# Sorted tokens without gaps, multiplied in 47 pieces, and rows of B issued a turn ahead of the scans

## What was changed

- The sorted tokens lie without gaps in 16 blocks of 128. A block and an expert that has tokens in it make a piece; there are at most 16 + 32 - 1 = 47, and 47 are always computed. A column of zeros and ones picks the piece's rows of the block. The zeroing of the buffer is gone.
- The weight of a token is multiplied into its normalized row before the scatter. VectorE builds the tables of the pieces, scales two pieces at a time in PSUM, and adds each to its block in SBUF; GpSimd scatters 16 blocks to the output.
- TensorE issues the rows of B for turn k + 1 in turn k, ahead of the sums, which now lag three turns instead of two; the mask's transpose goes to the end of the turn.
- Six of the eight pieces of delta go through PSUM, and ScalarE copies them to SBUF. ScalarE's queue loads the masks.

```diff
 # TensorE, in the turns
-                if k and k not in pool_turns:
-                    b_rows(k)
-                if 0 <= k - MASK_FROM < E:
-                    turn_mask(k - MASK_FROM, k % 4, 16 * ((k - MASK_FROM) // 4 + 1))
-                if k >= N and n == 2:
+                if k + 1 < TURNS and k + 1 not in pool_turns:
+                    b_rows(k + 1)
+                if k >= N and n == LAG:
                     pe.wait_ge(s_yT, g)
-                if k >= 2:
-                    sums(k - 2, (k - 2) % RING, first=(n == 2), last=(n == 1))
+                if k >= LAG:
+                    sums(k - LAG, (k - LAG) % RING, first=(n == LAG), last=(n == LAG - 1))
...
+                if 0 <= k - MASK_FROM < E:
+                    turn_mask(k - MASK_FROM, k % 4, 16 * ((k - MASK_FROM) // 4 + 1))
 # VectorE, delta and u
-                dve.scalar_tensor_tensor(delta[:, dh, cols], zb[:, m % 4, :], 0.0, soft[:, m % 4, :], ALU.max, ALU.add).then_inc(s_delta, 1)
+                to = delta[:, dh, cols] if m < 2 else delta_ps
+                dve.scalar_tensor_tensor(to, zb[:, m % 4, :], 0.0, soft[:, m % 4, :] if m < 2 else to, ALU.max, ALU.add).then_inc(s_delta, 1)
                 dve.wait_ge(s_delta, m + 1)
-                dve.tensor_tensor(u[:, dh, cols], delta[:, dh, cols], xnT[:, dh, cols], ALU.mult).then_inc(s_u, 1)
+                dve.tensor_tensor(u[:, dh, cols], to, xnT[:, dh, cols], ALU.mult).then_inc(s_u, 1)
 # VectorE, ahead of the masking of the weights
+            def tables():
+                then_next(dve.tensor_copy(off_i[:, :], base[:, :]))
+                then_next(dve.tensor_scalar(blk_i[:, :], off_i[:, :], P.bit_length() - 1, None, ALU.arith_shift_right))
...
+                then_next(dve.tensor_tensor(at_piece[:, :, :], vertex.unsqueeze(1).to_broadcast([P, PIECES, TB]),
+                                            cst[:, C_PIECE:C_PIECE + PIECES].unsqueeze(2).to_broadcast([P, PIECES, TB]), ALU.is_equal))
+                then_next(dve.tensor_reduce(of_piece, at_piece[:, :, :], AX.X, ALU.add))
...
+            tables()
 # VectorE, after the masking, in place of finish() for 16 quads
+            def scale_pair(p):
+                n = min(2, PIECES - 2 * p)
+                here = bank[:, 2 + p % 6, 0:n * D].rearrange("p (n d) -> p n d", d=D)
+                dve.wait_ge(s_mm, 2 * p + n)
+                dve.tensor_tensor(here, here, scale_bc[:, :].unsqueeze(1).to_broadcast([P, n, D]), ALU.mult).then_inc(s_scaled, 1)
+            def add_piece(i, b):
+                if i < TB:
+                    dve.wait_ge(s_xs[i], 16)
+                dve.wait_ge(s_scaled, i // 2 + 1)
+                if i:
+                    dve.wait_ge(s_acc, i)
+                acc = xs_sb[:, bass.ds(b, 1), SPAN:SPAN + D].rearrange("p b d -> p (b d)")
+                dve.scalar_tensor_tensor(acc, bank[:, 2 + i // 2 % 6, (i % 2) * D:(i % 2 + 1) * D], of_piece[:, i:i + 1], acc,
+                                         ALU.mult, ALU.add).then_inc(s_acc, 1)
...
+            for i in range(PIECES):
+                if i % 4 == 0:
+                    blocks = blocks_of(i)
+                add_piece(i, blocks[i % 4])
+                if i % 2 == 0 and i + 2 < PIECES:
+                    scale_pair(i // 2 + 1)
 # TensorE, the pieces
+            pe.wait_ge(s_wm, E // 8 - 1)
+            keep_clock(14, bank[:, 5, :])
+            pe.wait_ge(s_te, 1)
+            pe.wait_ge(s_wm, E // 8)
...
+            def multiply(i, e, b):
+                p = i // 2
+                if i < TB:
+                    pe.wait_ge(s_tsb, i + 1)
+                if p >= 6 and i % 2 == 0:
+                    pe.wait_ge(s_acc, 2 * (p - 6) + 2)
+                for part in range(4):
+                    mm = pe.matmul(bank[:, 2 + p % 6, (i % 2) * D:(i % 2 + 1) * D],
+                                   xsT[:, bass.ds(b, 1), part, :].rearrange("p b t -> p (b t)"),
+                                   wT[:, bass.ds(e, 1), part % 2, :].rearrange("p e o -> p (e o)"),
+                                   start=(part == 0), stop=(part == 3))
                 mm.then_inc(s_mm, 1)
 # GpSimd, the output
+            for b in range(TB):
+                last = PIECES if b == TB - 1 else pool.value_load(last_piece[0:1, b:b + 1], min_val=1, max_val=PIECES)
+                pool.wait_ge(s_xs[b], 16)
+                pool.wait_ge(s_acc, last)
+                here = xs_sb[:, b, :]
+                pool.indirect_dma_start(out_v, bass.IndirectOffsetOnAxis(ap=here[:, SPAN - 1:SPAN].bitcast(i32), axis=0),
+                                        here[:, SPAN:SPAN + D], None).then_inc(s_out, 16)
```

More of the change, by code:

```diff
@@ L14 @@
 LH = L // HC
-M = 64
 TILES = 64
[L17 to L21, removed]
+PIECES = TB + E - 1
+ROW = 2 * D + 1
 RING = 4
@@ L121, in selective_scan_then_routed_ternary_ffn @@
         upto = cand.rearrange("p t e -> p (t e)")
[L122 to L128, removed]
+        past = after[0:PIECES, 4 * TB * E:4 * TB * E + E]
+        at_piece = after[:, 4 * TB * E + E:4 * TB * E + E + PIECES * TB].rearrange("p (s t) -> p s t", t=TB)
+        AT = 4 * TB * E + E + PIECES * TB
+        vertex_0, vertex, of_piece = after[:, AT:AT + TB], after[:, AT + TB:AT + 2 * TB], after[:, AT + 2 * TB:AT + 2 * TB + PIECES]
+        xsT = xn[:, :, :].rearrange("p t d -> p (t d)").bitcast(fp16).rearrange("p (b q t) -> p b q t", b=TB, q=4)
         high_low = rows[:, :, 0:D].bitcast(fp16)
         x1 = rows[:, :, SPAN:SPAN + D]
-        top_w, token = rows[:, :, SPAN - 2], rows[:, :, SPAN - 1]
+        token = rows[:, :, SPAN - 1].bitcast(i32)
+        top_w = sb("top_w", [P, TB])
+        weighted = sb("weighted", [P, TB])
         mx = sb("mx", [P, TB])
@@ L137, in selective_scan_then_routed_ternary_ffn @@
         oh = spare[:, 0:TB * E // 2].bitcast(bf16).rearrange("p (t e) -> p t e", t=TB)
-        cnt, cnt_t, ntile, incl, base = (spare[:, TB * E // 2 + n * E:TB * E // 2 + (n + 1) * E] for n in range(5))
-        cnt, cnt_t = cnt.bitcast(i32), cnt_t.bitcast(i32)
+        off_i, blk_i, turn_at, incl, base = (spare[:, TB * E // 2 + n * E:TB * E // 2 + (n + 1) * E] for n in range(5))
+        off_i, blk_i = off_i.bitcast(i32), blk_i.bitcast(i32)
         pos_f = sb("pos_f", [P, TB])
         pos = sb("pos", [P, TB], i32)
[L142 to L146, removed]
+        te_f = route[0:PIECES, 0, L // 2:L // 2 + 1]
+        pieces = sb("pieces", [1, 2 * PIECES], i32)
+        last_piece = sb("last_piece", [1, TB], i32)
         bank = ctx.enter_context(nc.psum_tensor("bank", [P, 8, HC], fp32))
@@ L190, in selective_scan_then_routed_ternary_ffn @@
         s_delta = sem("delta_ready")
+        s_dsb = sem("delta_evacuated")
         s_u = sem("u_ready")
@@ L228, in selective_scan_then_routed_ternary_ffn @@
         s_pos = sem("positions_ready")
-        s_te = sem("tile_experts_ready")
+        s_te = sem("pieces_ready")
         s_scat = sem("scattered")
[L231 to L242, removed]
+        s_xs = [sem(f"sorted_block_loaded{b}") for b in range(TB)]
+        s_tps = sem("block_transposed")
+        s_tsb = sem("block_evacuated")
+        s_mm = sem("piece_multiplied")
+        s_scaled = sem("pieces_scaled")
+        s_acc = sem("piece_added")
+        s_out = sem("blocks_sent")
+        s_topw = sem("tokens_ready")
         x_v = x.rearrange("b (t p) d -> p b t d", p=P)
@@ L248, in selective_scan_then_routed_ternary_ffn @@
         PROMPT = 2
+        LAG = 3
         POOLED = TB - 4
@@ L279, in selective_scan_then_routed_ternary_ffn @@
         DELTA_AT = {2: 2, 5: 3, 12: 4, 14: 5, 16: 6, 18: 7}
+        COPY_AT = {k + 1: m for k, m in DELTA_AT.items()}
         PROJECT_AT = {7: 0, 9: 1}
@@ L446, in _ @@
                                         rows[:, t, :], None).then_inc(s_scat, 16)
[L450 to L458, removed]
+            pool.wait_ge(s_te, 1)
+            for b in range(TB):
+                last = PIECES if b == TB - 1 else pool.value_load(last_piece[0:1, b:b + 1], min_val=1, max_val=PIECES)
[4 more added lines that the diff above has]
+                                        here[:, SPAN:SPAN + D], None).then_inc(s_out, 16)
+            pool.wait_ge(s_out, 16 * TB)
         @block.scalar
@@ L496, in soft_part @@
                     act.wait_ge(s_delta, m - 3)
+                if m > 2:
+                    act.wait_ge(s_u, m)
                 act.activation(zb[:, m % 4, :], src, ACT.Identity, bias=bias)
@@ L501, in soft_part, with delta_out @@
                 act.wait_ge(s_exp, m + 1)
-                act.activation(soft[:, m % 4, :], soft[:, m % 4, :], ACT.Ln, bias=1.0).then_inc(s_soft, 1)
+                act.activation(soft[:, m % 4, :] if m < 2 else delta_ps, soft[:, m % 4, :], ACT.Ln, bias=1.0).then_inc(s_soft, 1)
+            def delta_out(m):
+                dh, c = m // 2 % DH, m % 2
+                cols = slice(m // 4 * L + c * HC, m // 4 * L + (c + 1) * HC)
+                act.wait_ge(s_u, m + 1)
```

(138 more changed lines are left out.)

113 lines of the change are left out of this document (45 added, 68 removed).

## The program it belongs to

```python
# layer 1, on xn = layernorm(x)
x_dbl = xn @ W_xproj.T                      # 64 for delta, 16 for B, 16 for C
delta = softplus(x_dbl[..., :64] @ W_dt.T + b_dt)
h = exp(delta * A) * h + delta * B * xn     # per feature and state, along 1024 tokens
y = sum_n(h * C) + D * xn
x = x + y
# layer 2, on xn = layernorm(x)
probs = softmax(xn @ router_w.T)            # 32 experts
e, w = argmax(probs), max(probs)
w_scaled = clip(round(weight / 0.5), -1, 1) * scale[:, None]
x = x + w * (xn @ (w_scaled * expert_masks[e]).T)
```

## The kernel as it stood

| | |
|---|---|
| median of 3 runs | 390.59 us (389.2 to 391.81) |
| the profiled execution's own time | 389.42 us |
| its span in the trace | 387.6 us |
| VectorE busy | 312.4 us (81%) |
| GpSimd busy | 273.5 us (71%) |
| TensorE busy | 259.4 us (67%) |
| ScalarE busy | 156.3 us (40%) |
| chain that ended last | VectorE 39%, TensorE 20%, DMA 16%, issue 15%, GpSimd 5% |
| moved by DMA | 79.32 MB |

### Profiler output for the unedited kernel

How to read it: one execution, slowest core, us unless ns; L and a number is a source line. 1 busy time by engine, 2 the same in 40 slices (tenths; PEclk the granted TensorE clock), 3 DMA queues, 4 the chain that set the end, 5 groups by cost and what they waited for, 6 DMA issues and landing times.

```text
span 387.6 us, 3839 instructions
## 1 busy us (share of the span) xinstructions
PE 259.4 (67%) x1188; PEld 142.5 (37%) x1188; DVE 312.4 (81%) x368; ACT 156.3 (40%) x210; POOL 273.5 (71%) x153
## 2 busy tenths in 40 slices
PE   0864997867777968579688858888791000899920
PEld 0531353321233633224354424444360000599910
DVE  2899999999998997777878795798889989185750
ACT  1477233380754535364334544132256130244500
POOL 0576887986867898686988686889724656067773
PEclk9985789995968999999999998899897555899975
DMA  7247999998973789867976957646000333988600
GB/s 256 78 122 227 282 293 291 304 305 267 315 195 142 252 255 272 248 223 222 274 272 232 285 170 224 235 162 223 32 1 0 137 149 150 327 275 284 190 19 0
DMA packets 36499, 79.32 MB, mean 205 GB/s; under 512 B 5043, under 2 KB 15805, under 8 KB 36480
## 3 DMA queue, kind: packets, MB, share of 16 engines
q1 hardware_dynamic: 32592, 72.07, 60.2%
q0 software_dynamic: 2816, 6.32, 4.3%
q10 hardware_dynamic: 1072, 0.70, 0.6%
HBM read 64.07 MB, written 17.09 MB: 209 GB/s over the span
## 4 chain that ended last, share of the span: by engine, by line
DVE 39%; PE 20%; DMA 16%; issue 15%; POOL 5%; ACT 3%; SPq 1%; POOLq 0%; DVEq 0%; ACTq 0%
PE bank L1013 11%; DMA mask_sb<-_L_ffn_expert_masks_dram 11%; DVE xs_sb L761 10%; DVE bank L756 8%; DMA out_dram<-cb,to_token 4%; DVE wT L885 3%; POOL out_dram L454 3%; DVE rows L729 2%; PE bank L981 2%; POOL xs_sb L403 2%; DMA x_sb<-in_L_attn_x_dram 2%; DVE st L781 1%; PE bank L1106 1%; DVE xn L691 1%; DVE rows L731 1%
## 5 line engine op out<-in xcount | busy, mean ns | idle before, releaser
L403 POOL TENSOR_TENSOR xs_sb<-xs_sb,cb 128x1024 f32<-128x1024 f32 x64 | 153.0, 2404 | 42.1 <-DVE xs_sb L761 28.5
L1013 PE MATMUL bank<-xs_sb,cst 128*128 128x512 f32 x256 | 139.5, 672 | 31.7 <-POOL xs_sb L403 23.7
L761 DVE TENSOR_TENSOR_SCAN xs_sb<-dA,bank 128x1024 f32<-128x1024 f32 x44 | 100.6, 2286 | 1.5
L1013 PEld LDWEIGHTS bank<-xs_sb,cst 128*128 128x128 f32 x256 | 49.4, 209 | 79.3 <-issue 35.5
L756 DVE TENSOR_TENSOR bank<-bank,rows 128x1024 f32<-128x1024 f32 x44 | 53.8, 1222 | 27.8 <-PE bank L981 27.4
L545 ACT ACTIVATE dA<-rows,a_neg 128x1024 f32<-128x1024 f32 x44 | 49.3, 1138 | 0.5 <-DVE rows L729 0.5
L545 ACT ACTIVATE bank<-rows,a_neg 128x1024 f32<-128x1024 f32 x20 | 22.3, 1117 | 66.0 <-DVE xs_sb L761 66.0
L454 POOL DMA_INDIRECT out_dram<-cb,to_token x32 | 31.8, 993 | 23.0 <-DVE cb L904 16.6
L395 POOL TENSOR_TENSOR xn<-xn,rows 128x1024 f32<-128x1024 f32 x16 | 39.0, 2436 | 5.5 <-DMA xn<-bc_rows 5.4
L533 ACT ACTIVATE wT<-bank 128x512 f16<-128x512 bf16 x32 | 19.0, 593 | 45.1 <-PE bank L997 45.1
L761 DVE TENSOR_TENSOR_SCAN xs_sb<-bank,xn 128x1024 f32<-128x1024 f32 x16 | 36.3, 2267 | 0.1
(11 more groups left out here) (137 smaller groups left out, 328.6 us busy)
## 6 DMA issues: line engine op xcount, KB each, us to landing
cb<-bc_rows SPq DMA_DIRECT2D x64, 512.0 KB, 4.8
sorted_tokens<-wT SPq DMA_DIRECT2D x32, 257.0 KB, 7.8
xn<-bc_rows SPq DMA_DIRECT2D x16, 512.0 KB, 6.8
mask_sb<-_L_ffn_expert_masks_dram SPq DMA_DIRECT2D x32, 256.0 KB, 5.2
xs_sb<-sorted_tokens SPq DMA_DIRECT2D x7, 1028.0 KB, 8.1
x_sb<-in_L_attn_x_dram SPq DMA_DIRECT2D x4, 512.0 KB, 7.6
mask_sb<-bc_rows SPq DMA_DIRECT2D x4, 512.0 KB, 5.2
xs_sb<-sorted_tokens SPq DMA_DIRECT2D x2, 514.0 KB, 4.2
```

What stands on the lines that cost most here:

```text
L403: pool.tensor_tensor(prod[:, j, :], h[:, j, :], cb[:, j, :], ALU.mult).then_inc(s_prod, 1)
L761: dve.tensor_tensor_scan(h[:, j, :], decays, bx, 0.0, ALU.mult, ALU.add).then_inc(s_scan, 1)
L1013: mm = pe.matmul(yacc[:, c * HC:(c + 1) * HC], ident, prod[:, j, c * HC:(c + 1) * HC], start=first, stop=last, skip_group_check=True)
```

## Timing with the edit

Change in run time: -5.1%.

The kernel now takes 368.8 us (median of 10 runs, 366.89 to 370.72), against 390.1 us before in the same session (10 runs): a ratio of 0.9489, 95% interval 0.9449 to 0.953. The span of the profiled execution went from 387.6 to 366.8 us.

A forecast was written before the change was run, and what follows sets the result against it. VectorE was taken to set the scans' pace, with GpSimd's products letting them end no earlier than about 240 us. 390.6 - 22 (scans) + 3 (tail) is about 371.5 us; predicted 371 us, 8 times in 10 between 359 and 384.

The forecast's parts named there:

- Rows of B a turn ahead remove VectorE's waits: In the scans: rows issued a turn ahead are there nearly always, ending VectorE's 27.4 us of idling for them.
- Delta and u read from PSUM take 0.7 us in place of 2.07: In the scans: six of eight delta-times-x products read PSUM, 0.7 us each instead of 2.07, about 8 us less on VectorE.
- Not all of this 35 us comes through: In the scans: GpSimd's 84 products (202 us) end scans no earlier than about 240 us, so 22 of 35 us gained.
- The tail costs 3 us more: After the scans: scalings and additions perhaps 48 us with waits and loads, tables 6 us, fewer scatters; net 3 us more.
- The way to the other side: Tail and scans: 0.6 us more on each of 47 additions (28 us), scans gain 15 us; about 404 us; slower 0.07.

## Review

### Why the prediction was right, and which terms were not

The time is 368.8 us; 371 us was forecast, 359 to 384 us as the range. The main cause of the gain is that VectorE, which sets the pace of the scans, lost its waits for TensorE's rows of B (27.8 us of idle before its products, 0.1 us after) and 15.0 us of work on delta and u (23.1 to 8.1 us): the scans end 39.9 us earlier. The multiplication of the 47 pieces, with its scalings and additions, gives 23.2 us of that back, mainly to register loads: with constants in their place the kernel took 349.2 us. Both were forecast in kind and both too small, by about as much.

- **Rows of B a turn ahead remove VectorE's waits.** Right in kind. With TensorE's old order alone put back, 20.3 us of the wait returned, the scans ended 18.1 us later and the kernel took 382.5 us.
- **Delta and u read from PSUM take 0.7 us in place of 2.07.** Right in kind, 0.692 us measured; the saving was put at 8 us and is 15.0. The forecast took the mean of all eight steps, two of which lie before GpSimd's products and were fast already (0.69 us in either kernel); the six in the scans took 2.52 us, and the step ahead of them, which makes delta, 1.33 us, now 0.67. With delta back in SBUF alone the kernel took 383.7 us. The trace has no counter for why the two SBUF inputs are slow beside GpSimd and one is not. The Trainium skill, SBUF — State Buffer, section Who interferes with whom, says that a VectorE instruction with two SBUF inputs contends with a GpSimd instruction that reads SBUF. The trace agrees: 0.69 us before GpSimd's products start, 2.52 us beside them, and 0.692 us beside them with one input in PSUM.
- **"Not all of this 35 us comes through", 22 us taken.** This step failed: 39.9 us came through. GpSimd's floor was placed nearly rightly (202 us of products from 34 us on make 236, put at about 240; the scans end at 242.0), but it was not taken as the forecast, only as a bound. Of the 42.7 us saved on VectorE 39.5 came through, with GpSimd busy for 39.3 and 40.0 of 40 us in the middle of the scans. A part was also unseen: before, TensorE waited 21.9 us for the masks of the experts, and by the order of its program the next rows of B lay behind that wait; the change loads them earlier. With order and delta both put back the scans still ended 10.7 us sooner than before, and VectorE's wait for the rows of B was 9.9 us shorter; the zeroing of the buffer, which was gone too, has no share in the first 110 us, where the engines' rows are alike. That these 10.7 us are the masks is read from the traces, not tried.
- **The tail costs 3 us more.** This step failed: it is 19.1 us. The terms that it states, a loop of 48 us in place of 30, 6 us for tables, and 2.5 and 4.8 us back for shorter arithmetic and overlap, come to 16.7 us; 3 us follow only if 16 scatters fewer give some 14 us back, a number that it doesn't state. The end behind the last addition gave back 6.6 us. Router, tables and masking, -1.3 us by those terms, became 2.5 us longer. In the loop the work on VectorE was right (39 us forecast, 38.9 measured), but waits and register loads were put at 9 us and are 21.3 (a loop of 60.2 us), the term that was furthest off. The loop before had such gaps too, 36.5 us for 30 us of work, which the sum put at nothing, so the loop grew by 23.7 us in place of 18. Before, a load of four registers from consecutive words took 0.34 us; with experts and blocks in alternate words it takes 0.96 to 0.99 us, and TensorE does two of them per four pieces in a row, at first in stops of 1.95 us in which it multiplies nothing. With the same values in two tables that begin at multiples of four words the loads took 0.33 us, the loop 44.0 us and the kernel 352.5 us; with constants and no loads 37.7 us and 349.2 us.
- **The way to the other side** (0.6 us more on each addition) was not far off: the loop's 21.3 us of gaps are 0.45 us for each of 47. It did not decide, since the scans gave 39.9 us and not 15. Its 404 us is 390.6 - 15 + 28; the tail's own 3 us, in which 9 us of such gaps stood already, were left out, and with them it is 390.6 - 15 + 3 - 9 + 28, about 398 us.

So the time was right by luck: 18 us too little in the scans met 16 us too little in the tail.

### What to carry to other kernels

An engine's idle time before one kind of instruction can be worth nearly its full length if the next engine's floor leaves room for it, as here: compute that floor and weigh it as a forecast, not only as a bound. A loop driven by register values is paid in loads in which the engine does nothing else (1.95 us for two of them here): lay the values out so that a load's words are consecutive and begin at a multiple of the load's length, as measured here for loads of four words, and count loads, and the gaps of the loop that is replaced, by engine and piece before counting arithmetic. Issue what another engine waits for ahead of work that itself waits, such as sums or a transpose of data still in flight.

### What the runs showed of the hardware

A load of four registers from SBUF took 0.33 to 0.34 us (medians) when its four words were consecutive and began at a multiple of four words, and 0.96 to 1.11 us when they were strided by two or began elsewhere. The Trainium skill, DMA: Bandwidth & Descriptors, section Latency and other measured facts, gives `tensor_load` a floor of about 600 ns, and doesn't say from which memory. The loads from SBUF here go below it, at 0.33 us, and the layout decides.

TensorE's granted clock, a mix of its two levels (1.2 and 2.4 GHz), changed with the same loads. With stops of 1.95 us it was 0.61 to 0.75 in eight of the ten stretches of about four pieces from 304 to 356.8 us, and the mean matmul of a piece took 347 ns; with all experts ahead of all blocks in the table, and stops of 1.31 us, the clock was 1.00 from 304.3 us to the loop's last matmul and the mean 280 ns. What the clock alone is worth of the loop's 9.5 us between these two was not tried apart from the stops.
